# The end of a feed-forward pipeline: the last gate and up product ahead of the previous down product, and the last store in four pieces

### What is the reference?

```
def _bitlinear(x, w):                      # scale, round and clip rows of x to -128..127; w to -1, 0, 1
    return jnp.einsum('bsi,oi->bso', _act_quant(x), _weight_quant(w))
gate = jax.nn.silu(_bitlinear(x, w_gate))  # x: 1250x1024, w_gate: 512x1024
up = _bitlinear(x, w_up)                   # w_up: 512x1024
return _bitlinear(gate * up, w_down)       # w_down: 1024x512
...
x = x + _L0_gnn_ref(xn, ...) + _L0_mix_ref(xn[None], ...)[0]
x = x + _L0_ffn_ref(_layernorm(x, axis=-1)[None], ...)[0]
```

### What was edited?

In the step b = 8 the gate and up products stand ahead of the down product on TensorE. On ScalarE the copy of the transposed q stands first in that step, before the hidden tile is rounded; gate's activation keeps its place behind the copy of the transposed hidden operand. On VectorE tile 8's two output halves move behind the hidden path of tile 9, just before the scale of the next down product (L1893 before). The last tile's store is issued as four DMAs: each half of 512 columns as soon as it is there, in 112 rows and 13 rows. All other steps keep their order.

```
--- before.py
+++ after.py
@@ -1664,7 +1664,14 @@
                     load_a(s, nxt)
                     sp.wait_ge(s_ln, b * LN_STEPS + 2 * LN_STEPS + 3)
                     load_x(s, nxt)
-                if down:
+                if down and isinstance(b, int) and b == NT - 1:
+
+                    for m in range(2):
+                        sp.wait_ge(s_o, b * 2 + 1 + m)
+                        for lo, hi in ((0, 112), (112, TR)):
+                            sp.dma_start(out[b * TR + lo:b * TR + hi, m * 512:(m + 1) * 512],
+                                         o[s][lo:hi, m * 512:(m + 1) * 512]).then_inc(s_st[s], 16)
+                elif down:
                     sp.wait_ge(s_o, b * 2 + 2)
                     sp.dma_start(out[bass.ds(b * TR, TR), :], o[s]).then_inc(s_st[s], 16)
 
@@ -1672,7 +1679,7 @@
             for s in range(2):
                 sp.wait_ge(s_a[s], 16 * (NT // 2 + 1))
                 sp.wait_ge(s_x[s], 16 * (NT // 2 + 1))
-                sp.wait_ge(s_st[s], 16 * (NT // 2 + 1))
+                sp.wait_ge(s_st[s], 16 * (NT // 2 + 1) + (48 if s == (NT - 1) % 2 else 0))
             sp.wait_ge(s_w[2], 16)
 
         @block.gpsimd
@@ -1727,6 +1734,16 @@
                     abs_sum(0)
                     abs_sum(1)
                     ternary(0)
+
+                last = gate_up and not edges
+
+                def qt_copy():
+                    act.wait_ge(s_qtp, b + 2)
+                    nc.scalar.activation(qt[:, :, 0:TR], ps_q[:, :].rearrange("p (k n) -> p k n", k=KD)[:, :, 0:TR],
+                                         ACT.Copy).then_inc(s_qt, 1)
+
+                if last:
+                    qt_copy()
                 if down:
                     act.wait_ge(s_hv, b * H_STEPS + 4)
                     nc.scalar.activation(hr, h, ACT.Identity, bias=rnd[:, 0:1],
@@ -1736,10 +1753,8 @@
                     act.wait_ge(s_htp, b + 1)
                     nc.scalar.activation(hqt[:, :, 0:TR], ps_h[:, 0:KI * P].rearrange("p (k n) -> p k n", k=KI)[:, :, 0:TR],
                                          ACT.Copy).then_inc(s_ht, 1)
-                if gate_up:
-                    act.wait_ge(s_qtp, b + 2)
-                    nc.scalar.activation(qt[:, :, 0:TR], ps_q[:, :].rearrange("p (k n) -> p k n", k=KD)[:, :, 0:TR],
-                                         ACT.Copy).then_inc(s_qt, 1)
+                if gate_up and not last:
+                    qt_copy()
                 if second:
                     abs_sum(2)
                 if edges:
@@ -1839,7 +1854,7 @@
                             out=z[:, m * 512:(m + 1) * 512], in0=ps_a[m][:, :],
                             scalar=norm[:, b + 2, 1:2] if isinstance(b, int) else norm[:, bass.ds(b + 2, 1), 1],
                             in1=bias[:, m * 512:(m + 1) * 512], op0=ALU.mult, op1=ALU.add))
-                if down:
+                def results():
                     dve.wait_ge(s_st[s], b * 8 + 16 - 8 * s)
                     for m in range(2):
                         dve.wait_ge(s_dn, b * 2 + 1 + m)
@@ -1848,6 +1863,10 @@
                                                        op0=ALU.mult, op1=ALU.add).then_inc(s_o, 1)
                     if edges or gate_up:
                         dve.wait_ge(s_o, b * 2 + 2)
+
+                last = gate_up and not edges
+                if down and not last:
+                    results()
                 if edges:
                     dve.wait_ge(s_x[s], b * 8 + 32 - 8 * s)
                     ln(nc.vector.scalar_tensor_tensor(out=x1[s][:, :], in0=z[:, :], scalar=0.0, in1=xin[s][:, :],
@@ -1936,7 +1957,7 @@
                     if second:
                         abs_total(1)
                     edge_sums(s, b, 1)
-                if down:
+                def down_product():
                     pe.wait_ge(s_tern, 3)
                     pe.wait_ge(s_ha, b * 3 + 3)
                     for k in range(KI):
@@ -1951,7 +1972,8 @@
                             ins = nc.tensor.matmul(ps_d[m], hqt[:, k, 0:TR], wdt[:, k, m * 512:(m + 1) * 512],
                                                    start=(k == 0), stop=(k == KI - 1))
                         ins.then_inc(s_dn, 1)
-                if gate_up:
+
+                def gate_up_product():
                     pe.wait_ge(s_lna, b * 4 + 8)
                     for k in range(KD):
                         ins = nc.tensor.transpose(ps_q[:, k * P:k * P + TR], q[:, k * P:(k + 1) * P],
@@ -1966,6 +1988,15 @@
                         for k in range(KD):
                             ins = nc.tensor.matmul(ps, qt[:, k, 0:TR], w[:, k, :], start=(k == 0), stop=(k == KD - 1))
                     ins.then_inc(s_gu, 1)
+
+                if gate_up and not edges:
+                    gate_up_product()
+                    down_product()
+                else:
+                    if down:
+                        down_product()
+                    if gate_up:
+                        gate_up_product()
                 if second:
                     abs_total(2)
```

### Where does the old version spend its time?

How to read it: one execution, slowest core, us unless ns; L and a number is a source line. 1 busy time by engine, 2 the same in 40 slices (tenths; PEclk the granted TensorE clock), 3 DMA queues, 4 the chain that set the end, 5 groups by cost and what they waited for, 6 DMA issues and landing times. The chain is left out here.

```text
span 1600.6 us, 28858 instructions
## 1 busy us (share of the span) xinstructions
PE 1400.6 (88%) x9668; PEld 1113.4 (70%) x9669; DVE 980.1 (61%) x1946; ACT 719.3 (45%) x1112; POOL 146.6 (9%) x254
## 2 busy tenths in 40 slices
PE   1998988878999999999899999998869986799993
PEld 1776766666877868778687786876748875566662
DVE  6777767749366394663936739367355656655553
ACT  3333232246555465564555645546410006554453
POOL 4443443400000000000000000000010000000000
PEclk9999999989999999999999999898569997899997
DMA  4212124140010010100101001020144546122121
GB/s 144 84 66 98 61 93 145 66 146 27 1 56 0 13 42 0 55 0 13 42 0 55 0 13 42 0 91 16 55 148 137 163 147 260 43 84 80 62 67 51
DMA packets 50743, 106.88 MB, mean 67 GB/s; under 512 B 16562, under 2 KB 31154, under 8 KB 50324
## 3 DMA queue, kind: packets, MB, share of 16 engines
q1 hardware_dynamic: 50708, 106.43, 19.7%
HBM read 74.17 MB, written 32.25 MB: 66 GB/s over the span
## 5 line engine op out<-in xcount | busy, mean ns | idle before, releaser
L1158 PE MATMUL a_psg<-a_x,a_wt 128*128 128x500 f32 (+1 forms) x1728 | 391.2, 375 | 9.8 <-DVE a_x L1000 4.6
L1158 PEld LDWEIGHTS a_psg<-a_x,a_wt 128*128 128x128 f32 x1728 | 301.7, 200 | 75.6 <-issue 21.1
L872 ACT ACTIVATE a_qf<-a_r 125x512 f32<-125x512 f32 (+2 forms) x176 | 103.0, 585 | 177.2 <-PE a_psa L1255 114.5
L1255 PEld LDWEIGHTS a_psa<-a_kv,a_qf 128*125 128x125 f32 x1280 | 161.3, 207 | 9.1 <-issue 7.4
L1255 PE MATMUL a_psa<-a_kv,a_qf 128*125 128x65 f32 x1280 | 162.0, 289 | 4.8 <-ACT a_qf L873 4.8
L409 DVE TENSOR_SCALAR n_ohs<-n_iotas,n_edget 125x1256 bf16<-125x1256 int16 x236 | 130.7, 554 | 44.8 <-issue 29.9
L1024 DVE SCALAR_TENSOR_TENSOR a_r<-a_u,a_psf 125x512 f32<-125x512 f32 (+2 forms) x176 | 110.3, 627 | 53.2 <-ACT a_u L861 51.8
L861 ACT ACTIVATE a_u<-a_psf,a_cround 125x512 f32<-125x512 f32 (+2 forms) x176 | 107.5, 643 | 63.3 <-PE a_psf L1198 39.7
L496 PE MATMUL n_psa<-n_ohd,n_ohs 125*128 125x75 bf16 x2320 | 105.0, 204 | 24.9 <-DVE n_ohd L412 18.8
L1499 PE MATMUL o_pso<-a_x,o_oh 128*125 128x512 f32 x480 | 117.3, 404 | 5.7 <-DVE o_oh L1417 5.7
L873 ACT ACTIVATE a_qf<-a_u,a_cquarter 125x512 f32<-125x512 f32 (+2 forms) x176 | 117.2, 666 | 0.0
(11 more groups left out here) (266 smaller groups left out, 2106.3 us busy)
## 6 DMA issues: line engine op xcount, KB each, us to landing
a_x<-at_scr SPq DMA_DIRECT2D x12, 625.0 KB, 8.8
at_scr<-n_at SPq DMA_DIRECT2D x50, 125.0 KB, 1.9
n_xin<-in_x_dram SPq DMA_DIRECT2D x12, 512.0 KB, 4.3
o_x<-in_x_dram SPq DMA_DIRECT2D x12, 512.0 KB, 4.0
a_x<-x_scr SPq DMA_DIRECT2D x12, 512.0 KB, 4.2
o_of<-o_scr SPq DMA_DIRECT2D x12, 500.0 KB, 6.0
y_scr<-n_y SPq DMA_DIRECT2D x10, 512.0 KB, 2.7
a_wraw<-in_wk_dram SPq DMA_DIRECT2D x10, 512.0 KB, 3.3
```

Of the source, the lines that this page charges most:

```text
L872: nc.scalar.activation(sin_out, rb[n % 2][0:rows, 0:size], ACT.Sin, scale=-TWO_PI)
L1158: ins = nc.tensor.matmul(bank[:, 0:size], wt[:, m, pw, k, :], xa[:, px, k, o:o + size], start=(n == 0), stop=(n == MM - 1))
L1255: ins = nc.tensor.matmul(acc[h][0:TR, i * DV:(i + 1) * DV], qf[:, h, f, i * TR:(i + 1) * TR], kv[:, h, f, :], start=(f == 0), stop=(f == N ...
```

### How fast was the old version?

| | |
|---|---|
| median of 3 runs | 1600.78 us (1598.2 to 1608.25) |
| profiled execution, its own time | 1602.33 us |
| its span | 1600.6 us |
| mean granted TensorE clock | 0.924 |
| step b = 8 and b = 9 | from about 1571 us to the end |
| end of step b = 8 on TensorE | 1583.1 us |
| last output on VectorE ends | 1593.9 us |

### Did it help?

Run time stayed within half a per cent, down by 0.45%.

The changed kernel takes 1594.34 us in the median of 17 runs (1591.68 to 1601.95), the kernel before 1601.7 us beside it (17 runs, 1595.67 to 1608.86). The ratio is 0.9955, with a 95% interval of 0.9941 to 0.9969: 7.2 us less, within 1%. The profiled execution of the changed kernel has a span of 1594.4 us and a mean granted clock of 0.921.

A forecast was written before the change was run, and what follows sets the result against it. In the last 30 us TensorE mostly waits and one dependency chain through all engines sets the end. Gains of 2.2 + 0.9 + 3.4 = 6.5 us (0.4%) gave 1594.3 us, range 1590.5 to 1599.0.

The forecast's parts named there:

- the new order: Gate and up of tile 9 start early: its quantised hidden tile is ready near 1585.8 instead of 1588.0, 2.2 us gained.
- the clock: Last down product: if the clock stays up after TensorE's shorter pause, 1.9 instead of 3.7 us; half given, 0.9 us.
- the store: After the last output: last store spread over 16 DMA engines instead of five, about 3.4 us gained.
- two further issues: In the last store: 0.6 us for further DMA issues, taken off the gain from spreading over 16 engines.
- given-back part: Tile 9's hidden path: gate's activation behind tile 8's transposes and copy (about 1.1 us), last clamp behind tile 8's outputs (0.8 us).
- about 1.4 us is lost there: On VectorE, tile 8's two outputs (1.6 us) ahead of the last clamp, which would wait only 0.8 us for ScalarE.
- The stated way to slower: Gate and up wholly at half clock (6.8 us), last product too, four-issue store with 2 KB rows no wider: 1602 us.

### Why was the prediction right?

The forecast was 1594.3 us, by a sum of 6.5 us: 2.2 for the new order, 0.9 for the clock, 3.4 for the store. The median was 1594.34 us, 7.2 us less by the ratio of 0.9955 (0.9941 to 0.9969), and 6.57 us less by the traces, counted from the end of tile 9's rounded operand (the input of its gate and up products): 2.65 ahead of the last output, nothing from the clock, 3.92 behind it. The total is right, and so are the two mechanisms, order and store. All three terms were off, and made up for each other. That the median lies within 0.04 us of the forecast is luck besides: the forecast set out from 1600.78 us, and the kernel before measured 1601.7 beside the changed one.

**The main cause is the store; the order is second.** With the four-piece store put alone into the old kernel, the time from the last output to the end was 2.78 us instead of 6.74, and the ratio 0.9980 (0.9965 to 0.9995). With the new order alone the path from the end of tile 9's rounded operand to the last output was 19.95 us instead of 22.81, and the ratio 0.9977 (0.9961 to 0.9992). The intervals overlap, so the runs' times can't rank the two; the traces can: 3.92 us of the 6.57 lie behind the last output, 2.65 ahead of it.

**The store: forecast 3.4 us, measured 3.9.** The reading was that the DMA share of 0.32 with a store of 125 rows means five of 16 engines. With all columns in 112 and 13 rows the share was 0.98, and the time behind the last output fell from 6.65 us (one store, new order) to 3.69 us. With halves of columns but all 125 rows it was 6.38 us. So the gain comes from the width; the early first half alone bought next to nothing, as on five engines the two halves queue one behind the other and their 2 KB rows keep the engines longer. Once the store was wide, halving took off a further 0.9 us. The Trainium skill says in "DMA: Bandwidth & Descriptors", section "Why a DMA increments its semaphore by 16 and not by 1", that a copy issued from SyncE runs on the largest number of engines, 16 at most, that divides the slowest dimension on both sides. The trace agrees: 125 has 5 as its largest such divisor, 5/16 is 0.31, and the measured share was 0.32; 112 has 16, and the measured share was 0.94 to 0.98. The packets fit it too: beside 125 packets of data the one store left 5 small ones (under 512 B), the store in 112 and 13 rows 29, which is 16 + 13. The term was too small since it charged two further issues (0.6 us) to the end in full: the last half of the wide store began to flow 0.8 us after the last output, against 0.7 us for the single store, and flowed for 1.0 us instead of 4.9. (The terms as written, 4.9 less 0.8 less 0.6, also give 3.5 and not 3.4.)

**The order: forecast 2.2 us with a given-back part, measured 2.65.** The steps were right in kind and place. Gate and up started early, at half clock: gate's eight matmuls took 3.67 us, and the pair ended 8.07 us after tile 9's rounded operand instead of 12.07; 4.1 us of gain was forecast there, 4.0 came. Of these, 1.3 went back: gate's activation waited 0.74 us behind the copy of the hidden operand (0.09 before), and the last clamp waited 0.88 us behind tile 8's outputs (0.10 before). The forecast took 1.9 us off, 1.1 for the first wait and 0.8 for the second; its words "about 1.4 us is lost there" do not enter its sum, though 1.4 is near the two measured costs together (0.65 and 0.78). With tile 8's outputs moved behind the clamp, the hidden operand was ready 0.77 us sooner after up's product, so that wait was on the path. The term was too small because the first of the two waits was over-sized, 1.1 us for 0.65: the trace shows the transposes started 0.16 us before up's last matmul ended, and the activation 0.11 us before the copy did (a matmul's end is modelled).

**The clock: forecast 0.9 us, an even chance of 1.8, measured nothing.** This step failed. The pause of TensorE shrank from 5.0 to 3.5 us, but the clock, 0.88 in the mean of the pause, was at 0.50 before the last product began, which took 3.67 us as before. With 13 unused matmuls in the pause the clock stayed at 1.00, the product took 1.94 us, and the time from the rounded hidden operand to the last output fell from 5.87 to 3.94 us. So the half clock costs 1.9 us there. A shorter pause didn't save it: three more kernels with the new order, which differed in the last store alone, lost the clock in the same 3.5 us pause, and with tile 8's outputs moved it was gone after a pause of only 2.75 us, while the old order with the new store kept it through 5.0 us. The half that the forecast gave was a guess from one trace, in which the clock had fallen 3.5 us after one last matmul and 4.8 us after another; the length of the pause was the wrong thing to weigh. What sets the moment of the fall stays open.

**The stated way to slower** had gate and up wholly at half clock, the last product too, and a store that flows no wider. The first was half true (the clock rose within up's product, 2.43 us for eight matmuls), the second true, at no loss against the kernel before, whose last product also took 3.67 us, and the third false.

### What carries over to other kernels?

Read the DMA share of a transfer while it flows alone: 0.32 with 125 rows says that five of 16 engines carry it, and a cut into 112 and 13 rows gave 0.94 to 0.98 and 3 us less where the kernel waits for nothing else; start a part early only once it is wide. In the drain of a pipeline, put the product that the longest remaining chain hangs on first, then look on every engine for work of the other tile that has landed ahead of that chain (here 1.3 us). What is freed at one place can come back at the store behind it: of 0.74 us gained by moving the outputs, 0.36 was left, in one trace. Thirteen unused matmuls in TensorE's pause gave 1.9 us here, in one trace; a pause shorter by 1.5 us gave nothing.

### What did the runs show of the hardware?

- Half rows are not half the work for a DMA engine. 500 KB in 125 rows of 4 KB kept its five engines busy for about 24.4 engine-microseconds (with the new order alone, a share of 0.228 of 16 over 6.7 us; 24.2 to 24.5 in the eight such stores that flowed alone in six traces), and in 2 KB rows for 27.2. Cut into 112 and 13 rows, the difference is smaller, with one trace for each row size in the new order: 26.1 in rows of 4 KB, 26.9 in rows of 2 KB.
- The clock doesn't fall at a fixed time after the last matmul. With the new order it fell 2.4 to 2.7 us after it, in all five traces without the extra matmuls (pauses of 2.75 and 3.5 us, means over the 3.5 us pauses 0.84 to 0.88); in the kernel before 3.5 and 4.8 us after; with the store changed alone it was still at 1.00 after 5.0 us, then fell when TensorE had taken up work again. The Trainium skill says of the clock gate's watch on activity, in "TensorE: Matmul & The Clock Gate", section "What's actually happening": "it doesn't reset when your kernel starts". These rows fit that: which matmuls run at half clock varies with where they fall, so a gain of one product's half clock is a chance, unless the engine is kept at work.
